# A graph attention layer on one core: a tile's projection and first down part move on TensorE to the front of the next tile

### What is the reference?

```python
def layer(x):
    z = ln(x, ln1_g, ln1_b)
    q, k, v = z @ Wq + bq, z @ Wk + bk, z @ Wv + bv       # (4096, 8, 64)
    scores = einsum('ehd,ehd->eh', q[row], k[col]) * scale + edge_bias
    p = exp(scores - segment_max(scores, row)[row])
    alpha = p / segment_sum(p, row)[row]
    att = segment_sum(alpha[:, :, None] * v[col], row) @ Wo + bo
    x = x + att
    z = ln(x, ln2_g, ln2_b)
    return x + silu(z @ W1 + b1) @ W2 + b2                # hidden 1024
out = layernorm(x + layer(x))
```

### Which lines change?

The projection of a tile stood at the end of the tile's stage 2, behind the V sums and the second up part. It now stands at the front of the next tile's stage 0, ahead of `sum_d(0)`. The first down part of the tile before that stood at the end of stage 0, behind the V sums and ahead of the second down part. It now stands right behind the projection. The last tile but one gets its projection after the loop.

```diff
+            pe.reg_mov(projected, 0)
...
             def body(t, stage):
+                if stage == 0:
+                    with pe.If(t > 1):
+                        pe.reg_add(projected, projected, 1)
+                        out_proj(pe.snap(projected))
+                        with pe.If(t > 2):
+                            pe.reg_add(oldest, oldest, 1)
+                            down(pe.snap(oldest), 0)
+                    pe.nop()
                 if stage == 1:
...
                         sum_v(3)
-                        with pe.If(t > 2):
-                            pe.reg_add(oldest, oldest, 1)
-                            down(pe.snap(oldest), 0)
                     with pe.If(t > 2):
                         down(pe.snap(oldest), 1)
...
-                if stage == 2:
-                    with pe.If(t > 0):
-                        out_proj(t)
...
                 further(pe, pe.snap(count, min_val=3, max_val=NBLK), lambda i: body(t, 3))
+            out_proj(NT - 1)
             turn_sum()
```

More of the change, by code:

```diff
@@ L1226, in _ @@
             pe.wait_ge(S["ng_out"], 16)
-            groups, now, ahead, count, older, oldest = (pe.alloc_register(f"pe_{n}") for n in ("groups", "now", "ahead", "count", "older", "oldest"))
+            groups, now, ahead, count, older, oldest, projected = (pe.alloc_register(f"pe_{n}") for n in ("groups", "now", "ahead", "count", "older", "oldest", "projected"))
+            pe.reg_mov(projected, 0)
             pe.reg_mov(older, 0)
```

### Where does the old version spend its time?

The page is one execution under the profiler, slowest core; times in us unless marked ns, Lnnn a source line. Parts: engine busy times, 40 slices in busy tenths (PEclk is TensorE's granted clock), DMA queues, the critical chain, the costliest instruction groups (busy, mean ns, idle before and its releaser), DMA issues.

```text
span 3908.1 us, 82087 instructions
## 1 busy us (share of the span) xinstructions
PE 3010.7 (77%) x18783; PEld 2322.6 (59%) x18783; DVE 2742.6 (70%) x6413; ACT 1742.4 (45%) x6426; POOL 2627.9 (67%) x2550
## 2 busy tenths in 40 slices
PE   4477777777777776476788888888888888888888
PEld 3354444444444443466677777776777677767775
DVE  9877767777777776465667767767767677666765
ACT  0011211211121111355666666766667666666664
POOL 0077777777777777677777777776767666666660
PEclk9977767777777777788999999999999999999999
DMA  6032322322232223766788787788687877777770
GB/s 258 34 85 73 88 74 75 81 82 76 73 88 79 70 76 90 266 234 228 243 275 278 248 279 269 259 269 281 227 265 258 270 252 265 253 260 264 236 254 28
DMA packets 273795, 719.21 MB, mean 184 GB/s; under 512 B 83219, under 2 KB 83411, under 8 KB 273510
## 3 DMA queue, kind: packets, MB, share of 16 engines
q0 software_dynamic: 211776, 585.54, 45.4%
q1 hardware_dynamic: 61990, 133.38, 11.2%
HBM read 717.02 MB, written 72.96 MB: 202 GB/s over the span
## 4 chain that ended last, share of the span: by engine, by line
PE 28%; issue 19%; POOL 18%; DVE 11%; DMA 9%; ACT 6%; DVEq 5%; ACTq 2%; POOLq 1%; SPq 0%; PEld 0%; PEldq 0%
POOL records L385 14%; PE bank L1245 11%; DMA records<-region_c,pos_i 6%; ACT region_c L667 6%; PE bank L1313 5%; PE bank L1303 5%; POOL region_a L498 3%; DVEq L235 2%; PE bank L1263 2%; PE bank L1288 2%; DVE region_c L929 2%; DVE region_c L779 2%; DVE region_c L878 2%; PE bank L1273 1%; DMA region_a<-kv,cols 1%
## 5 line engine op out<-in xcount | busy, mean ns | idle before, releaser
L498 POOL DMA_INDIRECT region_a<-kv,cols x1160 | 1340.1, 1155 | 511.3 <-issue 433.5
L385 POOL DMA_INDIRECT records<-region_c,pos_i x1024 | 1029.4, 1005 | 530.0 <-issue 514.8
L667 ACT ACTIVATE region_c<-region_a,pr 128x64 f32 x4640 | 1155.0, 336 | 33.3 <-issue 33.3
L929 DVE TENSOR_TENSOR region_c<-region_a,region_c 128x1024 f32 x580 | 674.7, 1221 | 340.9 <-issue 229.4
L1245 PE MATMUL bank<-ident,region_c 128*128 128x128 f32 x4640 | 647.7, 299 | 280.3 <-DVE region_c L929 280.2
L1245 PEld LDWEIGHTS bank<-ident,region_c 128*128 128x128 f32 x4640 | 614.6, 199 | 310.0 <-issue 290.8
L1263 PE MATMUL bank<-ident,region_c 128*128 128x128 f32 x4640 | 568.1, 276 | 77.0 <-ACT region_c L667 77.0
L1263 PEld LDWEIGHTS bank<-ident,region_c 128*128 128x128 f32 x4640 | 515.6, 144 | 110.9 <-ACT region_c L667 110.9
L1189 PE MATMUL bank<-region_c 64*128 64x64 f32 x2048 | 336.0, 330 | 208.5 <-issue 185.3
L1189 PEld LDWEIGHTS bank<-region_c 64*128 64x128 f32 x2048 | 317.7, 242 | 294.6 <-issue 269.2
L597 ACT COPY region_c<-region_a 128x64 f32 x128 | 32.4, 253 | 994.3 <-DMA records<-region_c,pos_i 994.3
(11 more groups left out here) (160 smaller groups left out, 3292.4 us busy)
## 6 DMA issues: line engine op xcount, KB each, us to landing
region_a<-srcT SPq DMA_DIRECT2D x128, 256.0 KB
region_a<-kv,cols POOLq DMA_INDIRECT x1160, 5.7
region_a<-hiT SPq DMA_DIRECT2D x128, 128.0 KB
x_rows<-region_c SPq DMA_DIRECT2D x32, 512.0 KB
records<-region_c,pos_i POOLq DMA_INDIRECT x1024
kv<-region_a SPq DMA_DIRECT2D x32, 512.0 KB
records<-region_c SPq DMA_DIRECT2D x32, 480.0 KB, 14.7
region_a<-in_x_dram SPq DMA_DIRECT2D x32, 256.0 KB
```

What stands on the lines that cost most here:

```text
L385: pool.indirect_dma_start(records, bass.IndirectOffsetOnAxis(ap=pos_i[j % 2][:, s:s + 1], axis=0), rec_w[j % 2][:, s, :], None).then_inc(S ...
L498: pool.indirect_dma_start(KV[r][:, s, :], None, kv, bass.IndirectOffsetOnAxis(ap=cols[r][:, s:s + 1], axis=0), bounds_check=L - 1, oob_is_ ...
L667: last = act.activation(vw[:, s, of], v_part[:, s, C + hd * D:C + (hd + 1) * D], ACT.Copy, scale=pr[:, s + 1, hd:hd + 1])
L929: last = dve.tensor_tensor(prods[:, of, :], kv_in[:, of, 0:C], q.unsqueeze(1).broadcast_to([P, 2, C]), ALU.mult)
```

### What were the times without the change?

| | |
|---|---|
| median of 3 runs | 3912.74 us (3911.22 to 3923.19) |
| profiled execution, its span | 3909.88 us, 3908.1 us |
| TensorE matmul busy | 3010.7 us, 77% |
| VectorE busy | 2742.6 us, 70% |
| GpSimd busy | 2627.9 us, 67% |
| ScalarE busy | 1742.4 us, 45% |
| chain that ended last | TensorE 28%, issue 19%, GpSimd 18%, VectorE 11%, DMA 9% |
| projection, L1288 (1640 to 3880 us) | 256 matmuls, 115.2 us |
| down parts, L1313 (1640 to 3880 us) | 496 matmuls, 218.0 us |

### What was predicted before the run?

It took TensorE's waits at tile fronts as the limit: net front cost about 2.1 us against 3.3 us gained, about 1 us a tile, 30 us, of which 10 kept: 3903 us, 8 times in 10 between 3845 and 3970.

### What happened to the run time?

The edit cost 2.6% of the run time.

The changed kernel takes 4016.1 us (median of 8 runs, 4009.9 to 4026.99) against 3914.0 us for the kernel before on the same chip: a ratio of 1.0262 with a 95% interval of 1.0247 to 1.0277, or 102 us slower. The forecast was 3903 us, 8 times in 10 between 3845 and 3970.

What follows compares the result with a forecast made beforehand.

Steps and rivals of the forecast that it cites:

- A small gain: Second part of the span: about 1 us a tile over 29 tiles, 30 us at most, 10 us kept.
- the two places which the work leaves: Behind a tile's third and first groups: about 1.3 and 2 us come forward, together about 3.3 us a tile.
- The score sums at the front: Sums after the wait take 3.65 us instead of 1.96, read as lower clock; about 1.5 us comes back.
- the front would be late: At a tile's front: about 9.6 us of work and load against a wait of about 6, 3.6 us late.
- the price of the load: TensorE's group count load at a tile's front: 2% of the chain, about 2.5 us a tile.
- the projection at full clock: At the next tile's front the moved projection was counted at 3.60 us.
- the unlikely case: At the front, the idle load makes the projection run at the lower clock, 1.7 us more; slower by over 0.3%: 0.33.
- strongest case against itself: At the front: load 4 us, projection 1.7 us longer, each tile loses about 2 us: 3970 us.
- An expectation behind the forecast: Follow-up's theory A, load behind moved work: about 4 us idle a tile ahead of the score sums, 3960 to 4010 us.

### Why was the prediction wrong?

**The main cause.** A small gain was forecast, and the kernel lost 102 us. At the head of each tile TensorE loads the tile's number of groups from DRAM into a register, and the change put its work behind that load. TensorE idles for 153.5 us in 30 tiles, 5.1 us a tile, before the moved projection can start, and the projections then run mostly at the lower clock and take 184.4 instead of 115.2 us. With the load ahead of the moved work the kernel took 4016.1 us. The same work with the same load behind it took 3895.98 us, and with no load on TensorE 3889.57 us, both faster than the kernel before (3921.82 us beside them). Before the change the same load was free: taking it out of that kernel left the time at 3919.81 against 3921.82 us. It lay under the wait for VectorE's first products.

**What was right.** The forecast held that at the two places which the work leaves the projection's leaving would bring 1.3 us forward and the first down part's about 2 us, because VectorE's products stand next in line. TensorE, freed of 3.44 and 3.43 us at these places, now waits 2.11 and 1.45 us there: 1.3 and 2.0 us came forward. The score sums at the front, which ran at a granted clock of 0.50 behind the wait, did go back to the full clock, 1.96 us in place of 3.65. The forecast also counted that the front would be late, only by too little.

**The step that failed: the price of the load.** The forecast named it, and priced it at 2.5 us a tile from VectorE's share of the chain of waits (2% of the span over 32 tiles). But a share of the chain holds only what of VectorE's load ended last, not the length of the load. On TensorE the address load has a median of 2.45 us and the value load one of 1.28; with the steps around them the stall is 5.1 us. TensorE's own load was not on the chain before, because it was hidden. Its rows stood in the trace of the kernel before all the same, with medians of 1.88 and 1.22 us, 3.1 us together.

**The second step: the projection at full clock.** The forecast took 3.60 us for the moved projection, and left the lower clock to the unlikely case. The projections took 184.4 / 32 = 5.8 us each on average, at a granted clock of 0.62 in the front looked at. The forecast's own strongest case against itself had both terms, with 4 us for the load and 1.7 us for the clock: 3970 us, still short.

**The sum with the measured terms.** Load, projection and first down part make a front of 5.1 + 5.8 + 3.4 = 14.3 us. It stands against a wait that was 6.0 us on average at the 30 fronts of the kernel before (3.15 to 8.07). Less 51 / 30 = 1.7 us of faster sums, the front is 6.6 us late. 3.3 us come forward behind it. That leaves 3.3 us a tile, 99 us in 30 tiles, of the 102 measured. The sign turned on 2.6 us of load and 2.2 us of clock a tile.

**An expectation behind the forecast fell as well.** With the load put behind the moved work, it was expected to stall TensorE there instead, and the kernel to take 3960 to 4010 us; it took 3895.98 us. Queued matmuls hid the load: at one front it ran from 2854.8 to 2860.7 while the matmuls ran until 2861.40.

**What stays open.** The projection's stall and its lower clock came and went together in every run, so their shares are read from the trace alone: 83 us more idle time, and 69 us of slower projections, against which 51 us come back, mostly in score sums at the full clock. Why only 26 to 32 us are won with the load out of the way (3921.82 to 3895.98 and 3889.57) was not tried apart. The lower clock is part of it: with the load behind the moved work all score sums took 616.8 us, against 584.0 us in the changed kernel. Behind a tile's third group, where they wait about 2.1 us for VectorE in both kernels, 18 of 27 were slow (3.59 us at a granted clock of 0.56 in the one looked at), against 5 of 27. What brought the clock down there is open. VectorE's own load shows as another limit: at one front of that kernel, its address load took 5.07 us, its products came 8.58 us after its last work, and TensorE, done with the moved work, still waited 0.61 us for them.

### What carries over to other kernels?

Before work is moved into an engine's idle time, look at what its sequencer does in that time: a register load or a wait in program order ahead of the new work isn't idle time that can be filled. Here it paid to put the work ahead of the load, so that the load ran under the queued matmuls. And price a step by its own rows, not by its share of the chain that ended last: what is hidden today has no share, and its price shows when something is put behind it.

### What did the runs show of the hardware?

TensorE's sequencer ran ahead of its matmuls: with the load behind the moved work, whose 16 matmuls took 7.1 us, it began the register load 0.5 us after the first of them had started, and ended it 0.7 us before the last one ended. The Trainium skill ("TensorE: Matmul & The Clock Gate", "Architectural detail: the array is 16× 32×32, not 1× 128×128") gives TensorE a queue of 64 instructions; the trace agrees in so far as the load, which stands behind these 16 matmuls and their weight loads in program order, began when nearly all of them were still to run.

A register load from DRAM took 947 to 4949 ns for the address and 671 to 3220 ns for the value on TensorE, with the gathers running beside it. What makes it vary so much was not tried. The Trainium skill ("DMA: Bandwidth & Descriptors", "Latency and other measured facts") gives a floor of about 600 ns for such a load; the trace agrees with the floor, and its medians are 2 to 4 times that.
